# Attention B: mirrored stack halves, and one transfer for a pair's row maxima

**Trace summary.** One profiled execution on the slowest core, in us unless ns is written; L12 is line 12 of the kernel. 1 busy time (PEld: TensorE's weight loads), 2 busy tenths in 40 slices (PEclk: granted clock), 3 DMA queues, 4 the chain that ended last, 5 costly groups with the idle time before them and its releaser, 6 DMA issues.

```text
span 945.5 us, 19835 instructions
## 1 busy us (share of the span) xinstructions
PE 913.3 (97%) x6720; PEld 489.2 (52%) x6720; DVE 773.5 (82%) x1812; ACT 598.1 (63%) x1323; POOL 618.5 (65%) x668
## 2 busy tenths in 40 slices
PE   5899999999999999999999999998999989999998
PEld 2455555555555555545555555554445534444553
DVE  6878887887878888787788888888988889996764
ACT  4677766666666576666666666556454469997341
POOL 4788876968768687696877868731559745553221
PEclk9999999999999999999999999999999999999999
DMA  9177385483755638548365664855342943221145
GB/s 341 37 196 174 66 208 133 75 212 80 140 165 112 153 65 209 135 71 214 62 152 176 105 152 74 157 152 100 61 97 54 175 83 62 42 43 24 24 90 157
DMA packets 256005, 114.10 MB, mean 121 GB/s; under 512 B 244144, under 2 KB 244784, under 8 KB 251312
## 3 DMA queue, kind: packets, MB, share of 16 engines
q1 hardware_dynamic: 246400, 70.41, 40.3%
q10 hardware_dynamic: 9520, 42.50, 13.0%
HBM read 49.84 MB, written 2.10 MB: 55 GB/s over the span
## 4 chain that ended last, share of the span: by engine, by line
PE 77%; DVE 7%; ACT 5%; POOL 3%; DMA 3%; issue 3%; SPq 2%; DVEq 0%; ACTq 0%; POOLq 0%
PE bank L1266 16%; PE bank L1267 16%; PE bank L1268 16%; PE bank L1747 4%; PE bank L1365 3%; PE bank L1367 3%; PE bank L1366 3%; PE bank L1385 3%; PE bank L1387 3%; PE bank L1386 3%; PE bank L1653 2%; PE bank L1679 2%; DMA bw_lo<-bw_hi 2%; ACT bank L989 1%; DVE bank L1977 1%
## 5 line engine op out<-in xcount | busy, mean ns | idle before, releaser
L621 POOL TENSOR_TENSOR rt<-rt 128x512 f32<-128x512 f32 x80 | 101.5, 1272 | 133.8 <-DVE rt L1962 133.8
L1994 DVE SCALAR_TENSOR_TENSOR bw_hi<-bank,rden,bw_hi 128x128 f16<-128x128 f32 (+3 forms) x256 | 123.2, 543 | 60.6 <-ACT bw_hi L1025 60.6
L989 ACT ACTIVATE bank<-bank,shift,c_score 128x128 f32<-128x128 f32 (+3 forms) x256 | 147.2, 604 | 2.1
L1977 DVE CUSTOM_DVE_ANT_0 bank<-bank,mask_w 128x512 f32<-128x512 f32 (+3 forms) x256 | 117.6, 518 | 21.7 <-PE bank L1367 21.7
L1025 ACT ACTIVATE bw_hi<-bank,rden 128x128 f16<-128x128 f32 (+3 forms) x256 | 114.2, 534 | 22.8 <-DVE rden L1987 22.7
L984 ACT ACTIVATE shift<-smax,c_score 128x4 f32<-128x4 f32 x64 | 19.0, 297 | 155.5 <-DVE smax L1977 155.5
L628 POOL TENSOR_TENSOR arena<-rt,arena 128x512 f16<-128x512 f32 x80 | 92.2, 1157 | 8.6 <-ACT arena L973 7.8
L1267 PE MATMUL bank<-xt,wq_hi 128*128 128x512 f16 x256 | 97.0, 379 | 0.5 <-issue 0.4
L1266 PE MATMUL bank<-wo_hi,arena 128*128 128x512 f16 x256 | 97.0, 379 | 0.0
L1268 PE MATMUL bank<-wo_hi,arena 128*128 128x512 f16 x256 | 97.0, 379 | 0.0
L1267 PE MATMUL bank<-wo_lo,arena 128*128 128x512 f16 x256 | 97.0, 379 | 0.0
(11 more groups left out here) (241 smaller groups left out, 2457.1 us busy)
## 6 DMA issues: line engine op xcount, KB each, us to landing
qcode<-in_q_codes ACTq DMA_DIRECT2D x7, 1024.0 KB, 5.0
qscale<-in_q_scales ACTq DMA_DIRECT2D x7, 1024.0 KB, 7.2
ocode<-in_o_codes ACTq DMA_DIRECT2D x7, 1024.0 KB, 4.9
oscale<-in_o_scales ACTq DMA_DIRECT2D x7, 1024.0 KB, 7.8
kvcode<-in_k_codes ACTq DMA_DIRECT2D x8, 256.0 KB, 7.5
kvcode<-in_v_codes ACTq DMA_DIRECT2D x8, 256.0 KB, 7.9
kvscale<-in_k_scales ACTq DMA_DIRECT2D x8, 256.0 KB, 8.0
kvscale<-in_v_scales ACTq DMA_DIRECT2D x8, 256.0 KB, 9.6
```

The costliest lines, as they stand in the source:

```text
L989: act.activation(a_rows(i, s), a_rows(i, s), ACT.Exp, bias=shift[:, s % 2, c:c + 1], scale=c_score[:, 0:1], accum_out=bank[3][:, SUMS_AT + ...
L1977: dve.tensor_tensor_reduce(bank[bk][:, o:o + (i + 1) * P], bank[bk][:, o:o + (i + 1) * P], mask_w[:, S - (i + 1) * P:S], 1.0, LOWEST, ALU. ...
L1994: dve.scalar_tensor_tensor(out=p_row[:, s % 2, LO_AT[i]:LO_AT[i] + P_STEP * i + 1:P_STEP], in0=turned_back(i, s), scalar=rden[:, s % 2, c: ...
```

**Timings so far.**

| | before |
|---|---|
| median of three runs | 947.43 us (945.92 to 947.48) |
| profiled execution | 947.2 us |
| its span | 945.5 us |
| PE / DVE / ACT / POOL busy in the span | 97% / 82% / 63% / 65% |
| PE / DVE / ACT busy, 788 to 860 us | 69.70 / 70.38 / 70.14 of 72 us |

**Computes.**

```python
x = x + attn_a(layernorm(x), ...)      # 32 heads of 128, dequantised weights
x = x + ffn(layernorm(x), ...)         # 8 experts, top 2, rank 64
x = x + attn_b(layernorm(x), ...)      # the change acts here
x = x + ffn(layernorm(x), ...)

def attn_b(resid):                     # resid: 2 x 512 tokens x 512
    q = (resid @ Wq) as 32 heads of 16;  k, v = as 8 heads of 16
    q, k = rope(q), rope(k)            # one k head serves four q heads
    att = q k^T / sqrt(16), causal
    return (softmax(att) @ v) @ Wo
```

**Patch.** The 64 columns of a head are four blocks of 16. Before, both heads of a pair had (high, high, low, maxima) for queries. Now the second head of a pair has them mirrored, so that the four rows of a pair's maxima lie side by side (62 to 65) and one transfer copies them instead of two. The copies that write the high parts become two instructions for queries and two for keys. All placements are issued by SyncE; the first pair's is issued before the second pair's transpose, except in set 1, where both transposes come first. The last two query tiles are transposed later, in sets 2 and 5, from a stack that now lies in `ctx_b`, and a wait of ScalarE in set 1 goes.

```diff
@@ -141,7 +141,8 @@
 
 
 
-MAX_AT = 3 * B_HD
+
+MAX_AT = B_ST - 2
 MAX_DN, MAX_W = 2.0 ** -15, -2.0 ** 15
 LOADS = 10
 SPARE_LOAD = SETS * LOADS - 3
@@ -361,9 +362,9 @@
         rq1 = staged("rq1", [P, 2, D], F32)
         rq2 = staged("rq2", [P, 2, D], F32)
         rk1, rk2 = (hs[:, 1, c0:c0 + 2 * P].rearrange("p (i n) -> p i n", i=2) for c0 in (0, 2 * P))
-        staged("before_q_stack", [P, 2, KV_HEADS * 2 * B_ST], F16)
-        q_stack = staged("q_stack", [P, 2, B_HEADS * B_ST], F16)
         stage.close()
+
+        q_stack = ctx_b[:, ST:NT].rearrange("p t n -> p (t n)").bitcast(F16).rearrange("p (i n) -> p i n", i=2)
 
         pt = sb("pt", [P, 8, TRI], F32)
         rden_b = sb("rden_b", [P, ST, GROUP], F32)
@@ -426,7 +427,6 @@
                              "bv_done", "bq_lo", "bk_lo"))
         bkept, zeros_done, stacks_set = (sem(n) for n in ("bkept", "zeros_done", "stacks_set"))
         d_mturn = [sem(f"d_mturn{c}") for c in range(2)]
-        d_mfirst = [[sem(f"d_mfirst{c}{i}") for i in range(2)] for c in range(2)]
         d_m = [sem(f"d_m{i}") for i in range(3)]
         d_mrows = [[sem(f"d_mrows{c}{i}") for i in range(2)] for c in range(2)]
         d_q, d_k = ([sem(f"{n}{i}") for i in range(2)] for n in ("d_q", "d_k"))
@@ -458,19 +458,6 @@
 
             n = NT * ph + t
             return n % 3, 16 * (n // 3 + 1)
-
-        def max_turned(q, c):
-
-            return (d_mfirst[c][q], 16) if q < 2 else (d_mturn[c], 16 * (q - 1))
-
-        def place_max(eng, q, c):
-
-            j, b = set_place(q)
-            eng.wait_ge(*max_turned(q, c))
-            for f in range(2):
-                two = slice(f * P // 2 + MAX_AT, f * P // 2 + MAX_AT + 2)
-                eng.dma_start(qt_b[two, 2 * j + c, b * S:(b + 1) * S], m_turned[two, q % 2, c]
-                              ).then_inc(d_mrows[c][q % 2], 16)
 
         def rows_landed(c, t):
 
@@ -539,29 +526,38 @@
             def turn_max(q, c):
                 sp.wait_ge(bsplit_done, 2 * q + c + 1)
                 if q >= 2:
-                    sp.wait_ge(d_mrows[c][q % 2], 32 * (q // 2))
+                    sp.wait_ge(d_mrows[c][q % 2], 16 * (q // 2))
                 sp.dma_start_transpose(m_turned[:, q % 2, c].rearrange("p (i n) -> p i n", n=P),
-                                       m_stack[:, q % 2, c].rearrange("p i n -> p (i n)")).then_inc(max_turned(q, c)[0], 16)
+                                       m_stack[:, q % 2, c].rearrange("p i n -> p (i n)")).then_inc(d_mturn[c], 16)
+
+            def place_max(q, c):
+
+                j, b = set_place(q)
+                sp.wait_ge(d_mturn[c], 16 * (q + 1))
+                four = slice(MAX_AT, MAX_AT + 4)
+                sp.dma_start(qt_b[four, 2 * j + c, b * S:(b + 1) * S], m_turned[four, q % 2, c]
+                             ).then_inc(d_mrows[c][q % 2], 16)
 
             sp.wait_ge(stacks_set, 2)
             for t in range(NT - 2):
                 turn_queries(t)
                 turn_keys(t)
-            turn_max(0, 0)
-            place_max(sp, 0, 0)
-            turn_max(0, 1)
-            turn_queries(NT - 2)
+            for c in range(2):
+                turn_max(0, c)
+                place_max(0, c)
             turn_max(1, 0)
-            place_max(sp, 1, 0)
             turn_max(1, 1)
-            turn_queries(NT - 1)
+            place_max(1, 0)
+            place_max(1, 1)
             for q in range(2, SETS):
                 turn_max(q, 0)
-                if 3 <= q < 5:
+                place_max(q, 0)
+                if q in (2, 5):
+                    turn_queries(NT - 2 + q // 5)
+                elif q in (3, 4):
                     turn_keys(NT - 5 + q)
                 turn_max(q, 1)
-                place_max(sp, q, 0)
-                place_max(sp, q, 1)
+                place_max(q, 1)
             for t in range(NT):
                 turn_rows(3, t)
             o_out = out.rearrange("b s d -> (b s) d").rearrange("(t p) d -> p t d", p=P)
@@ -801,16 +797,16 @@
                 pool.wait_ge(d_m[place], landed)
             pool.memset(m_stack[:].rearrange("p k c i n -> p (k c i n)").bitcast(F32), 0.0).then_inc(zeros_done, 1)
             twice = float(np.full(2, MAX_W, np.float16).view(np.float32)[0])
-            pool.memset(q_stack[:].rearrange("p i n -> p (i n)").bitcast(F32).rearrange(
-                "p (g w) -> p g w", w=B_ST // 2)[:, :, MAX_AT // 2:], 0.0).then_inc(stacks_set, 1)
+            pool.memset(q_stack.rearrange("p i n -> p (i n)").bitcast(F32).rearrange(
+                "p (g w) -> p g w", w=B_ST)[:, :, 3 * B_HD // 2:5 * B_HD // 2], 0.0).then_inc(stacks_set, 1)
             pool.memset(k_stack.rearrange("p i n -> p (i n)").bitcast(F32).rearrange(
-                "p (g w) -> p g w", w=B_ST // 2)[:, :, MAX_AT // 2:], twice).then_inc(stacks_set, 1)
+                "p (g w) -> p g w", w=B_ST)[:, :, 3 * B_HD // 2:5 * B_HD // 2], twice).then_inc(stacks_set, 1)
 
             def keys_low(t):
-                pool.wait_ge(bk_hi, t + 1)
-                st = k_stack[:, t % 2].rearrange("p (h e a d) -> p h e a d", h=KV_HEADS, e=4, a=2)
+                pool.wait_ge(bk_hi, 2 * t + 2)
+                st = k_stack[:, t % 2].rearrange("p (h e d) -> p h e d", h=KV_HEADS, e=8)
                 rk = rk1[:, t % 2].rearrange("p (h d) -> p h d", d=B_HD).unsqueeze(2)
-                pool.tensor_tensor(st[:, :, 0:4:2, 1], rk.broadcast_to([P, KV_HEADS, 2, B_HD]), st[:, :, 0:4:2, 0],
+                pool.tensor_tensor(st[:, :, 1:7:5], rk.broadcast_to([P, KV_HEADS, 2, B_HD]), st[:, :, 0:6:5],
                                    ALU.subtract).then_inc(bk_lo, 1)
 
             def queries_rot(t):
@@ -825,9 +821,9 @@
 
             def queries_low(t):
                 i2 = t % 2
-                pool.wait_ge(bq_hi, t + 1)
-                st = q_stack[:, i2].rearrange("p (h a e d) -> p h a e d", h=B_HEADS, a=2, e=2)
-                pool.tensor_tensor(st[:, :, 1, 0], rq1[:, i2].rearrange("p (h d) -> p h d", d=B_HD), st[:, :, 0, 0],
+                pool.wait_ge(bq_hi, 2 * t + 2)
+                st = q_stack[:, i2].rearrange("p (h e d) -> p h e d", h=B_HEADS // 2, e=8)
+                pool.tensor_tensor(st[:, :, 2:6:3], rq1[:, i2].rearrange("p (h f d) -> p h f d", f=2, d=B_HD), st[:, :, 0:7:6],
                                    ALU.subtract).then_inc(bq_lo, 1)
 
             def b_split(q, c):
@@ -835,10 +831,10 @@
                 n = 2 * q + c
                 m = smax_b[:, q % 2, c].rearrange("p f i -> p i f")
                 low = low_b[:, c].rearrange("p f i -> p i f")
-                term = m_stack[:, q % 2, c].rearrange("p i (f n) -> p i f n", f=2)[:, :, :, MAX_AT:MAX_AT + 2]
+                term = m_stack[:, q % 2, c, :, MAX_AT:MAX_AT + 4].rearrange("p i (f n) -> p i f n", f=2)
                 pool.wait_ge(bs_read, STEP_AT[(q,) + LAST_OF[c]] + 1)
                 if q >= 2:
-                    pool.wait_ge(*max_turned(q - 2, c))
+                    pool.wait_ge(d_mturn[c], 16 * (q - 1))
                 pool.tensor_tensor(low, m, max_dn[:].unsqueeze(1).broadcast_to([P, ST, 2]), ALU.mult).then_inc(bsplit, 1)
                 pool.wait_ge(bsplit, 2 * n + 1)
                 pool.tensor_tensor(term[..., 0], low, one[:].unsqueeze(1).broadcast_to([P, ST, 2]), ALU.mult
@@ -996,9 +992,6 @@
                 for i in which:
                     if q == 1 and i == 0:
                         act.wait_ge(bq_lo, NT)
-                    if q == 1 and i == 5:
-                        act.wait_ge(d_q[0], 16 * HALF)
-                        act.wait_ge(d_q[1], 16 * HALF)
                     act.wait_ge(bk_ps, LOADS * q + i + 1)
                     ps = key_bank(LOADS * q + i)
                     if i < 8:
@@ -1217,15 +1210,18 @@
                 act.wait_ge(bq_rot, t + 1)
                 if t >= 2:
                     act.wait_ge(d_q[t % 2], 16 * (t // 2))
-                st = q_stack[:, i2].rearrange("p (h a e d) -> p h a e d", h=B_HEADS, a=2, e=2)
-                rq = rq1[:, i2].rearrange("p (h d) -> p h d", d=B_HD).unsqueeze(2)
-                act.activation(st[:, :, 0], rq.broadcast_to([P, B_HEADS, 2, B_HD]), ACT.Copy).then_inc(bq_hi, 1)
+                st = q_stack[:, i2].rearrange("p (h e d) -> p h e d", h=B_HEADS // 2, e=8)
+                rq = rq1[:, i2].rearrange("p (h f d) -> p h f d", f=2, d=B_HD)
+                for f, at in ((0, 0), (1, 6)):
+                    act.activation(st[:, :, at:at + 2], rq[:, :, f].unsqueeze(2).broadcast_to([P, B_HEADS // 2, 2, B_HD]),
+                                   ACT.Copy).then_inc(bq_hi, 1)
                 act.wait_ge(bk_rot, t + 1)
                 if t >= 2:
                     act.wait_ge(d_k[t % 2], 16 * (t // 2))
-                st = k_stack[:, i2].rearrange("p (h e a d) -> p h e a d", h=KV_HEADS, e=4, a=2)
+                st = k_stack[:, i2].rearrange("p (h e d) -> p h e d", h=KV_HEADS, e=8)
                 rk = rk1[:, i2].rearrange("p (h d) -> p h d", d=B_HD).unsqueeze(2)
```

(13 more changed lines are left out.)

**After the run.** New time over old: 1.0053, so slower.

| | before | after |
|---|---|---|
| median | 947.48 us | 952.96 us |
| lowest to highest of seven runs | 945.03 to 949.11 | 949.45 to 954.72 |
| ratio after / before | | 1.0053, 95% interval 1.0038 to 1.0067 |
| span of the profiled execution | 945.5 us | 952.4 us |
| TensorE's waits for the placed maxima, 740 to 900 us | 2.6 us, 1 wait | 9.3 us, 7 waits |

The kernel became slower, by 5.0 us by the ratio (0.0053 x 947.48) and 5.5 us by the medians. The forecast was 944.2 us, a gain of about 3 us.

A forecast was written before the change was run, and what follows sets the result against it. The prediction took three engines as nearly full from 788 us to attention B's end, leaving only the sets' start to gain: 3.2 - 0.2 = 3.0 us, perhaps half more, giving 944.2 us, 8 times in 10 between 942.4 and 946.5.

The forecast's parts named there:

- the wait in set 0 would go: Start of the sets: placing set 0's second-pair maxima earlier from SyncE frees 2.38 + 0.85 = 3.2 us of VectorE's idle time.
- half a microsecond more: After the sets' start: later small waits behind the slow clock shrink as well, perhaps half a microsecond beyond the 3.0 us.
- nothing would give it back: From 788 us to attention B's end: three engines nearly full, so a shorter placement gains nothing in itself there.
- The doubled copies of ScalarE: ScalarE's stack copies, two for each: 0.4 us more for each of eight tiles, but 0.2 us counted once, first tile.
- The way named to the slower side: Copies paid in full, 3.2 us, and the wait back at set 1's maxima: about 950 us; slower by over 0.2%: 0.06.

**Why the prediction was wrong.**

The main cause of the loss is the order in which SyncE issues a set's four DMAs. With the first pair's placement ahead of the second pair's transpose, SyncE waits for a landing twice in a set, one after the other, and can issue nothing meanwhile. TensorE then waited 9.3 us in seven waits for placed maxima, where it had waited 2.6 us once. Put back to transpose, transpose, placement, placement, with all else of the change kept, the kernel took 945.14 us instead of 952.96 (ratio to the kernel before 0.9966, interval 0.9952 to 0.998, instead of 1.0053).

The table has the time on TensorE between key products of the profiled executions, from which gains and losses can be placed. Each is the start of a pair's first key product less that of an earlier one (before, first column: 774.04 - 759.28). "Serial order" is transpose, placement, transpose, placement. The executions took 947.2, 954.1, 944.9, 943.7, 969.5 and 946.5 us, from top to bottom; the second, fourth and fifth are away from their medians by 1.2 to 4.3 us.

| kernel | set 0 to set 1's second pair | from there to set 5's second pair | from there to set 15 |
|---|---|---|---|
| before | 14.76 | 26.94 | 67.15 |
| after | 10.66 | 33.91 | 70.12 |
| after, order put back | 10.66 | 28.21 | 67.16 |
| after, tiles behind the second transpose | 10.67 | 29.28 | 67.15 |
| before, serial order | 14.76 | 35.21 | 78.79 |
| new stacks, old order | 14.35 | 26.94 | 67.15 |

- **That the wait in set 0 would go.** Right. It was 2.6 us, with a clock of 0.76 behind it, and both are gone. The sets' start became 4.1 us shorter (14.76 less 10.66), where 3.2 us of VectorE's idle time had been counted and half a microsecond more allowed. What removed the wait is the issue order, with the placement on SyncE and ahead of the query tile, and not the single transfer: with one transfer a pair but the old order and queues, 2.2 us of the wait remained.
- **That nothing would give it back, since the engines are full after 788 us and a shorter placement gains nothing there.** This is the step that failed. It asked only whether a faster placement could help in the full stretch, and took SyncE's queue to be free, so the term stood at nothing. The sets after set 1 became 10.0 us longer, where with the order put back they were 1.3 us longer. For the new order lengthens the queue's own work: a landing takes 2.35 us, a placement's issue 0.6, so a set takes 2 x (2.35 + 0.6 + 0.1) = 6.1 us of SyncE in sequence, against a set of 6.75 us: 0.65 us are left, and late landings use them up: from the transpose of set 6's first pair (804.11 us) to that of set 15's second (870.29), 9.5 sets, SyncE's loop took 6.97 us a set. In sets 2 to 5 a tile's transpose comes on top, 1.2 to 1.9 us to issue. These sets lost 7.0 us (33.91 less 26.94), the later ones 3.0 (70.12 less 67.15); less the 4.1 won at the start this is the 5.8 us by which the sets were longer. Put into the kernel before, with its two transfers a pair and no other edit, the same order made a loop of 7.3 us a set and took the kernel from 947.22 to 965.92 us. With the changed kernel's four tiles moved behind the second transpose and the serial order kept, the kernel took 948.00 us (ratio 1.0004): of the 8.2 us between the change and the order put back (1.0053 less 0.9966; 7.6 us by the medians), 4.6 come from where the tiles stand and 3.6 from the serial order itself (4.7 and 2.9 by the medians). The split is a rough one, as the kernel with the order put back keeps its tiles between the two transposes.
- **Issue early, wait late.** The Trainium skill, "DMA: Bandwidth & Descriptors", section "Rules for kernel authors", advises, for overlapping a DMA with compute, to issue the DMA early and wait on its semaphore late, so that the fixed setup cost overlaps. The traces show the same between two DMAs of one queue: with both transposes issued first, at 1.2 us each, most of a landing's 2.35 us passes during issues, and with a wait after each, 9.3 us of waits reach TensorE.
- **The doubled copies of ScalarE.** 0.2 us was charged for each added instruction, and only once in the sum, for the first tile; a pair measures 0.1 us longer than the single one. Leaving the other tiles out was right in kind: with the new stacks and the old order the kernel took 946.75 us, ratio 0.9994 (0.9981 to 1.0006).
- **The way named to the slower side.** It had the copies paid eight times, 3.2 us, and the wait coming back in set 1, 950 us. The time did end up beyond that, but not by that way: set 1's placement caused no wait, and 3.2 us for the copies lie far outside the interval of the new stacks with the old order (at most 0.6 us slower). The prediction did not look at the new order in sets 2 to 15.
- **What the gain would have been.** Without the serial order 3.2 us were measured (0.34% of 947.22; 2.1 us by the medians) for the 3.0 forecast. Even there 1.3 us were lost in sets 2 to 5 (28.21 less 26.94), with one wait of 0.8 us for the maxima in set 5, where a query tile now stands between the two transposes.

What stays open is why the serial order without the tiles in the way still costs 3.6 us (ratio 1.0004 against 0.9966). Late landings that the 0.65 us of slack can't take in are the likely reason. For the change itself the trace shows them at work: its three waits after set 5 (0.59, 0.63 and 1.24 us) each stand behind a placement issued 4.1 to 4.4 us after its transpose (817.65, 852.37 and 860.44 us) instead of 2.35. For the kernel with the tiles moved it is argued and not shown: its profiled execution, the fastest of ten, has late landings too, but no wait after set 5.

**What to carry to other kernels.**

Before a placement is moved ahead in a queue, write down the queue's own loop: every wait in it stops all that stands behind it, so a landing waited for twice in a period counts twice, though each transfer has become shorter. Issue all transposes of a period first and their dependents after, and compare the loop, with the rare extra work and a late landing or two, with the period. A queue that no engine waits for today has slack to be measured, not slack for granted.

**What the runs showed of the hardware.**

Some landings are seen up to 2 us later than others, and in the trace after the change each landing over 3 us had an instruction packet moving ahead of its last packets. One transpose after the change was issued at 848.00 us, and its placement at 852.37 instead of some 2.35 us later. The DMA share over the first part of that wait, 847.9 to 850.0 us, and the second, 850 to 852.4 (each digit the busy share of a fortieth), with the queues that moved anything in the second:

```profile
DMA  0000000000001100000000001589999999510100
```

```profile
DMA  0000009000000000000000000000000000000000
...
q8 instruction: 1, 0.02, 2.5%
q1 hardware_dynamic: 3, 0.00, 0.1%
```

The bulk of the transpose is through by 849.9 us. Its landing ends with 32 packets of 4 bytes. Thirty of them start from 849.85 to 850.1 us, and the last two only between 851.2 and 851.4:

```profile
q1 hardware_dynamic: 30, 0.00, 5.5%
```

```profile
q1 hardware_dynamic: 2, 0.00, 1.4%
```

Between them a 16 KB instruction packet starts at 850.36 us and takes 0.96 us (2.5% of 16 engines over 2.4 us), so it ends at 851.32, where the last two start at 851.31. The same holds for the other placements of the later sets that came 4.0 to 4.3 us after their transposes, at 817.65, 835.12 and 860.44 us: the last two small packets start within 0.02 us of the end of an instruction packet (816.46, 834.01 and 859.39 us). That they queue behind it on one DMA engine is the reading that fits; the views don't tell the 16 engines apart. An undisturbed landing is seen 0.35 us after its last packet and these 1.05 to 1.20 us after it, and that part is not explained.

Of the 28 transposes of maxima in sets 2 to 15, eight have such a packet starting during their landing, and those took 2.95 to 4.37 us. Of the other twenty, nineteen took 2.31 to 2.67 us, and one behind a query tile 2.99. The 3.93 us behind a key tile are among the eight (packet at 784.15 us). No run moves the packets, so that the lateness is theirs rests on these coincidences. The Trainium skill, "Runtime: NRT & Kernel Launch", section "Instruction fetch mechanics", says that instruction memory is refilled in blocks of 16 KiB, which the sequencer fetches by a DMA queue of its own, and that the cost of crossing a block is mostly hidden. The packets here are of that size (60 packets, 0.98 MB over the kernel before). The kernel before agrees, with no wait of TensorE for placed maxima after set 0. After the change it is not hidden: three waits after set 5 (0.59 to 1.24 us) stand behind placements so delayed.

A stall on TensorE also has a second price, in its clock. With the serial order put into the kernel before, TensorE waited 3.32 us until 793.74 us, and the granted clock from 792 to 796 us was 0.64. From 796 to 800 us the clock was still 0.51, about the lower level of 1.2 GHz, when TensorE was busy for all of the 4.00 us:

```profile
796.00:800.00 4.00, 4.00 (x40) 2.04 (x37) 1.82 (x3) 1.94 (x4) 0.99 (x2) 0.51 0.49 99
```
